# A delta-rule and expert kernel: a quarter of the first normalisation on ScalarE, base products held back, constants, drain and loads rearranged

### What does this kernel compute?

```python
mod = (_silu(L0_c) @ L0_wmod).reshape(L0_c.shape[0], 6, 1, -1)
sa, ca, ga, sb, cb, gb = (mod[:, 0], mod[:, 1], mod[:, 2], mod[:, 3], mod[:, 4], mod[:, 5])
ga = (2 * (ga >= 0) - 1) * jnp.maximum(jnp.abs(ga), 0.25)
gb = (2 * (gb >= 0) - 1) * jnp.maximum(jnp.abs(gb), 0.25)
h = _layernorm(x, axis=-1) * (1 + ca) + sa
x = x + ga * _L0_attn_ref(h, ...)   # chunked delta rule: gates, unit rows rk, solve with I + M, scan over 64-token chunks; returns h + o @ W_out.T
h = _layernorm(x, axis=-1) * (1 + cb) + sb
x = x + gb * _L0_ffn_ref(h, ...)    # one of 8 experts by argmax affinity: h + relu(layernorm(h) @ w1.T + b1) @ w2.T + b2, gated by sigmoid
return x
```

### What was edited?

- In `h_of`, tiles 3 and 7 of each piece of eight are normalised by ScalarE (`normalise_share`), as x times rstd plus an offset that VectorE computes first (`nm1`); VectorE does the other six and waits for ScalarE's two before it scales the piece.
- GpSimd's base products of the groups wait until a later piece has been normalised by VectorE (`s_n1`).
- The bounding of the last modulation rows (`bounded(5)`), the difference `gb_diff`, `w_out_ga`, and two constant rows move from the end of VectorE's front to its joins; the clears of `x_blk` move to GpSimd, ahead of its diagonal blocks.
- The three idle products of each of the last four steps of TensorE's scan are left out.
- SyncE reads the first rows of four tiles before it waits for the last scatters, waits for the last six scatters in the order of their chunks, and then issues four loads in a row; TensorE does the first expert's up product before the second tile's transpose.

```diff
@@ -159,8 +159,6 @@
         c_exp = sb("c_exp", [P, B])
         c_sig = sb("c_sig", [P, B])
         silu_bc = work[:, 1024:1024 + B * P].rearrange("p (b q) -> p b q", b=B)
-        g_mag = work[:, 2048:2048 + 2 * B * D]
-        g_sgn = work[:, 2560:2560 + 2 * B * D]
         w_write_sb = sb("w_write_sb", [P, D])
         w_gates_sb = sb("w_gates_sb", [P, 3])
         w_out_sb = sb("w_out_sb", [P, D])
@@ -178,6 +176,7 @@
         st = sb("st", [P, 8, 6])
         mv = sb("mv", [P, NT, 2])
         rstd = sb("rstd", [P, NT])
+        nm1 = sb("nm1", [P, NT])
         ss = sb("ss", [P, NT])
         rinv = sb("rinv", [P, NT])
         nrm = sb("nrm", [P, NT])
@@ -240,8 +239,12 @@
         s_ga = sem("ga_done")
         s_mods = sem("mods_done")
         s_nega = sem("exp_a_log_done")
+        s_xclear = sem("right_side_of_solve_cleared")
         s_var1 = sem("ln1_stats")
         s_rstd1 = sem("ln1_rstd")
+        s_nm1 = sem("ln1_offsets")
+        s_share = sem("share_normalised")
+        s_n1 = sem("pieces_normalised")
         s_h = sem("h_done")
         s_ss = sem("h_squares")
         s_rinv = sem("h_norms")
@@ -437,17 +440,24 @@
             sp.wait_ge(s_oTp, NCH)
             sp.dma_start(b2_bc, b2.partition_broadcast(P)).then_inc(s_b2, 16)
 
+            def first_row(k):
+                return sp.value_load(sched_i[0:1, bass.ds(k, 1)], min_val=0, max_val=E * REGION)
+
+            def load_from(r, u):
+                sp.dma_start(tile_rows[u], bucket[bass.ds(r, P), :]).then_inc(s_load[u], 16)
+
+            def load(k, u):
+                load_from(first_row(k), u)
+
             sp.wait_ge(s_blank, 32)
             sp.wait_ge(s_rows, 1)
-            for r in range(RING):
-                n_sc = len(range(r, NCH, RING)) * B
-                sp.wait_ge(s_sc[r], 16 * n_sc)
-
-            def load(k, u):
-                r = sp.value_load(sched_i[0:1, bass.ds(k, 1)], min_val=0, max_val=E * REGION)
-                sp.dma_start(tile_rows[u], bucket[bass.ds(r, P), :]).then_inc(s_load[u], 16)
-
-            for u in range(UNROLL):
+            firsts = [first_row(u) for u in range(4)]
+            for n in range(NCH - RING, NCH):
+                sp.wait_ge(s_sc[n % RING], 16 * B * (n // RING + 1))
+
+            for u in range(4):
+                load_from(firsts[u], u)
+            for u in range(4, UNROLL):
                 load(u, u)
 
             with sp.Fori(0, K_LOOP - UNROLL, UNROLL) as i:
@@ -520,6 +530,7 @@
             for g in range(NG):
                 ts = slice(4 * g, 4 * g + 4)
                 pool.wait_ge(s_h, g + 1)
+                pool.wait_ge(s_n1, min(g // 2 + 2, 4))
 
                 link(pool.tensor_tensor(wkbe_all[:, ts, :].rearrange("p (n b) d -> p n b d", b=B),
                                         h_all[:, ts, :].rearrange("p (n b) d -> p n b d", b=B), mod_rows(2), ALU.mult))
@@ -543,6 +554,11 @@
                     pool.wait_ge(s_mdiag, NQ * part + q + 1)
 
             pool.wait_ge(s_rke, NCH)
+            pool.wait_ge(s_mod, 2)
+            pool.memset(x_blk, 0.0).then_inc(s_xclear, 1)
+            pool.wait_ge(s_xclear, 1)
+            pool.memset(work[:, 1024:2048][:, 0:1024:Q + 1], 1.0).then_inc(s_xclear, 1)
+            pool.wait_ge(s_xclear, 2)
             diagonal_blocks(0, range(0, 4))
             diagonal_blocks(1, range(4, 8))
             pool.wait_ge(s_rkTp, NG)
@@ -630,6 +646,14 @@
                 link(act.activation(lntmp[:, ts], mv[:, ts, 1], ACT.Ln, bias=eps_t[:]))
                 act.activation(rstd[:, ts], lntmp[:, ts], ACT.Exp, scale=-0.5).then_inc(s_rstd1, 1)
 
+            def normalise_share(i):
+
+                act.wait_ge(s_nm1, i + 1)
+                for t in range(8 * i + 3, 8 * i + 8, 4):
+                    ins = act.activation(h_all[:, t, :], x_all[:, t, :], ACT.Identity, bias=nm1[:, t:t + 1],
+                                         scale=rstd[:, t:t + 1])
+                ins.then_inc(s_share, 1)
+
             def squares(i):
                 for g in (2 * i, 2 * i + 1):
                     act.wait_ge(s_h, g + 1)
@@ -660,8 +684,11 @@
 
             rstd1(0)
             rstd1(1)
+            normalise_share(0)
             for i in range(4):
                 squares(i)
+                if i < 3:
+                    normalise_share(i + 1)
                 if i >= 2:
                     rkT_copy(i - 1)
                 rk_of(i)
@@ -880,23 +907,33 @@
                 groups = (2 * i, 2 * i + 1)
                 hv = [h_all[:, 4 * g:4 * g + 4, :].rearrange("p (n b) d -> p n b d", b=B) for g in groups]
                 mod = [mods[:, m, :, :].unsqueeze(1).to_broadcast([P, 2, B, D]) for m in range(2)]
+                ts = slice(8 * i, 8 * i + 8)
+                dve.scalar_tensor_tensor(nm1[:, ts], mv[:, ts, 0], -1.0, rstd[:, ts], ALU.mult,
+                                         ALU.mult).then_inc(s_nm1, 1)
                 normed, scaled = [], []
                 for g in groups:
-                    for t in range(4 * g, 4 * g + 4):
+                    for t in range(4 * g, 4 * g + 3):
                         ins = dve.tensor_scalar(h_all[:, t, :], x_all[:, t, :], mv[:, t, 0:1], rstd[:, t:t + 1],
                                                 ALU.subtract, ALU.mult)
-                    normed.append(done(ins))
+                    if g == groups[0]:
+                        normed.append(done(ins))
+                    else:
+                        ins.then_inc(s_n1, 1)
+                dve.wait_ge(s_share, i + 1)
                 for j in range(2):
-                    after(normed[j])
+                    if j == 0:
+                        after(normed[j])
+                    else:
+                        dve.wait_ge(s_n1, i + 1)
                     scaled.append(done(dve.tensor_tensor(hv[j], hv[j], mod[1], ALU.mult)))
                 for j in range(2):
                     after(scaled[j])
                     dve.tensor_tensor(hv[j], hv[j], mod[0], ALU.add).then_inc(s_h, 1)
 
 
-            def bounded(m):
+            def bounded(m, scratch):
                 g = mods[:, m, :, :].rearrange("p b d -> p (b d)")
-                mag, sgn = g_mag[:, 0:B * D], g_sgn[:, 0:B * D]
+                mag, sgn = scratch[:, 0:B * D], scratch[:, B * D:2 * B * D]
                 dve.tensor_scalar(sgn, g, 0.0, 2.0, ALU.is_ge, ALU.mult)
                 link(dve.scalar_tensor_tensor(mag, g, -1.0, g, ALU.mult, ALU.max))
                 link(dve.tensor_scalar(mag, mag, 0.25, None, ALU.max))
@@ -919,7 +956,7 @@
                 ins = dve.tensor_copy(mods[:, 2, b, :], lo[:, 2 * P:3 * P])
             after(done(ins))
             h_of(0)
-            bounded(2).then_inc(s_ga, 1)
+            bounded(2, work[:, 2048:3072]).then_inc(s_ga, 1)
             ln1_stats(2)
             h_of(1)
             ln1_stats(3)
@@ -932,21 +969,10 @@
                 dve.tensor_scalar(mods[:, 4, b, :], hi[:, P:2 * P], 1.0, None, ALU.add)
                 ins = dve.tensor_copy(mods[:, 5, b, :], hi[:, 2 * P:3 * P])
             rows_there = done(ins)
-            dve.wait_ge(s_ga, 1)
             after(rows_there)
-            link(bounded(5))
-            dve.tensor_tensor(gb_diff[:], mods[:, 5, 1, :], mods[:, 5, 0, :], ALU.subtract)
             dve.wait_ge(s_w, 16 * N_SMALL)
             dve.wait_ge(s_const, N_CONST)
 
-            dve.tensor_tensor(w_out_ga[:], w_out_sb[:].unsqueeze(1).to_broadcast([P, B, D]), mods[:, 2, :, :],
-                              ALU.mult)
-            dve.tensor_scalar(region_bf[:], iota8[:], float(REGION), float(P), ALU.mult, ALU.add)
-            dve.tensor_scalar(rev8[:], iota8[:], -1.0, float(E), ALU.mult, ALU.add).then_inc(s_mods, 1)
-
-            dve.wait_ge(s_mod, 2)
-            link(dve.memset(x_blk, 0.0))
-            dve.memset(work[:, 1024:2048][:, 0:1024:Q + 1], 1.0)
             for g in (NG - 2, NG - 1):
                 dve.wait_ge(s_rkTp, g + 1)
                 dve.wait_ge(s_rkT, g)
@@ -1004,6 +1030,7 @@
                 ins = dve.tensor_copy(y_cmp[quad(q), ts, :], m_all[quad(q), ts, quad(q)])
             link(ins)
             dve.wait_ge(s_mdiag, 4 * NQ)
+            dve.wait_ge(s_xclear, 2)
             dve.transpose(m_blk, y_cmp[:].rearrange("p t j -> p j t")).then_inc(s_xinit, 1)
             dve.wait_ge(s_xinit, 1)
             solved = [None, None]
@@ -1038,6 +1065,9 @@
 
 
             dve.memset(S[:, 0, :, :], 0.0).then_inc(s_S, 1)
+            dve.wait_ge(s_ga, 1)
+            dve.tensor_tensor(w_out_ga[:], w_out_sb[:].unsqueeze(1).to_broadcast([P, B, D]), mods[:, 2, :, :],
+                              ALU.mult).then_inc(s_mods, 1)
 
 
             def join64_copy(k):
@@ -1059,8 +1089,14 @@
                 join64_copy(k)
                 if k < len(LATE_VB):
                     late_vb(LATE_VB[k])
-
-
+            dve.tensor_scalar(region_bf[:], iota8[:], float(REGION), float(P), ALU.mult, ALU.add)
+            dve.tensor_scalar(rev8[:], iota8[:], -1.0, float(E), ALU.mult, ALU.add)
```

(14 more changed lines are left out.)

### What did one profiled run look like?

One profiled execution on the slowest core, in us unless ns is written; L12 is line 12 of the kernel. 1 busy time (PEld: TensorE's weight loads), 2 busy tenths in 40 slices (PEclk: granted clock), 3 DMA queues, 4 the chain that ended last, 5 costly groups with the idle time before them and its releaser, 6 DMA issues.

```text
span 325.5 us, 8062 instructions
## 1 busy us (share of the span) xinstructions
PE 257.5 (79%) x2167; PEld 216.4 (66%) x2168; DVE 248.1 (76%) x979; ACT 209.4 (64%) x729; POOL 156.1 (48%) x234
## 2 busy tenths in 40 slices
PE   0868297599666768999999988476899999999960
PEld 0325276477555557899989888341499999989950
DVE  3899997468899962379999999966178777777860
ACT  2086674399799942558897686563477777677720
POOL 6065562487486010033476766787034444444450
PEclk9965659599999967999999999857899999999995
DMA  7720000000000250000012722143323233333200
GB/s 199 193 83 1 0 2 0 0 3 1 0 0 4 62 198 2 2 0 3 19 52 70 275 81 69 41 141 111 85 76 99 83 95 90 99 85 90 81 30 0
DMA packets 20211, 20.57 MB, mean 63 GB/s; under 512 B 7616, under 2 KB 18116, under 8 KB 19920
## 3 DMA queue, kind: packets, MB, share of 16 engines
q1 hardware_dynamic: 17392, 13.78, 15.3%
q0 software_dynamic: 2784, 6.37, 5.5%
HBM read 12.56 MB, written 8.01 MB: 63 GB/s over the span
## 4 chain that ended last, share of the span: by engine, by line
PE 43%; DVE 27%; ACT 14%; issue 7%; DMA 3%; POOL 1%; SPq 1%; ACTq 1%; DVEq 0%
PE bank L1648 11%; PE bank L1658 10%; DVE h_all L886 5%; PE bank L1430 2%; ACT kd_all L710 2%; ACT wkbe_all L708 2%; ACT vb_all L717 2%; DMA x_all<-x 2%; PE bank L1526 2%; PE bank L1365 2%; PE bank L1533 2%; DVE ring L1085 2%; DVE h_all L894 1%; DVE h_all L891 1%; DVE st L871 1%
## 5 line engine op out<-in xcount | busy, mean ns | idle before, releaser
L606 POOL DMA_INDIRECT out<-h_all,vb_all x39 | 38.2, 978 | 52.7 <-DVE h_all L1304 51.2
L1658 PE MATMUL bank<-m_all,h_all 128*128 x312 | 42.3, 278 | 2.6 <-ACT h_all L837 1.2
L1648 PE MATMUL bank<-vb_all,rk_all 128*128 128x128 f32 x312 | 43.3, 282 | 0.0
L1283 DVE TENSOR_SCALAR h_all<-bank,b_sb 128x128 f32<-128x128 f32 x78 | 23.9, 347 | 24.5 <-PE bank L1648 18.0
L1658 PEld LDWEIGHTS bank<-m_all,h_all 128*128 128x128 f32 x312 | 37.9, 191 | 4.7 <-issue 4.6
L1648 PEld LDWEIGHTS bank<-vb_all,rk_all 128*128 128x128 f32 x312 | 37.8, 191 | 0.1
L589 POOL DMA_INDIRECT bucket<-work,slot_i x32 | 32.0, 1001 | 8.0 <-issue 7.7
L1365 PE MATMUL bank<-ones_bf,ident_bf 128*128 128x512 bf16 x93 | 32.0, 493 | 4.6 <-DVE h_all L894 2.3
L580 POOL TENSOR_TENSOR ring<-ring,mods 128x256 f32<-128x256 f32 x16 | 11.6, 726 | 43.7 <-DVE ring L1085 43.7
L830 ACT ACTIVATE vb_all<-bank,ln_b_sb,ln_g_sb 128x128 f32<-128x128 f32 x39 | 17.9, 459 | 20.5 <-PE bank L1640 18.1
L826 ACT ACTIVATE rk_all<-rkT_all 128x512 f32 x39 | 24.5, 633 | 6.7 <-issue 6.3
(11 more groups left out here) (253 smaller groups left out, 821.2 us busy)
## 6 DMA issues: line engine op xcount, KB each, us to landing
vb_all<-bucket SPq DMA_DIRECT2D x39, 130.0 KB, 2.1
x_all<-x SPq DMA_DIRECT2D x8, 256.0 KB, 5.4
rkT_all<-w_t SPq DMA_DIRECT2D x1, 2048.0 KB, 7.6
m_all<-w_t SPq DMA_DIRECT2D x1, 2048.0 KB, 8.5
bucket<-blank SPq DMA_DIRECT2D x1, 1040.0 KB, 5.7
out<-h_all,vb_all POOLq DMA_INDIRECT x39, 2.3
bucket<-work,slot_i POOLq DMA_INDIRECT x32, 2.8
h_all<-b SPq DMA_DIRECT2D x1, 512.0 KB, 4.3
```

What stands on the lines that cost most here:

```text
L606: pool.indirect_dma_start(out=out_rows, out_offset=bass.IndirectOffsetOnAxis(ap=tile_rows[u][:, COL_ID:COL_ID + 1].bitcast(U32), axis=0), ...
L1283: ins = dve.tensor_scalar(hidT[u % 2][:, c * P:(c + 1) * P], bank[2 + u % 2][:, c * P:(c + 1) * P], b1_sb[:, c:][:, bass.ds(e // P, 1)], 0 ...
L1648: ins = pe.matmul(bank[2 + 2 * half + u % 2][:, at * P:(at + 1) * P], w1_tile[:, u % 4, c * P:(c + 1) * P], zT[u % 2], start=True, stop=True)
L1658: ins = pe.matmul(bank[6 + u % 2][:, 0:D], hidT[u % 2][:, c * P:(c + 1) * P], w2_rows[:, c * D:][:, bass.ds(e, D)], start=(c == 0), stop=( ...
```

### What were the times without the change?

| what | value |
|---|---|
| median time of 3 runs | 326.97 us (326.44 to 327.51) |
| the profiled execution's own time | 327.68 us |
| its span | 325.5 us |
| busy TensorE (products) | 257.5 us, 79% |
| busy VectorE | 248.1 us, 76% |
| busy ScalarE | 209.4 us, 64% |
| busy GpSimd | 156.1 us, 48% |
| chain that ended last, by engine | TensorE 43%, VectorE 27%, ScalarE 14%, issue 7%, DMA 3% |

### Did it help?

Run time went down by 0.66%.

| | before | after |
|---|---|---|
| median time | 326.97 us | 324.93 us |
| ratio, with its 95% interval | | 0.9934 (0.9909 to 0.996) |
| the profiled execution, and its span | 327.68, 325.5 us | 324.93, 323.0 us |
| granted TensorE clock over the span | 0.89 | 0.894 |

A forecast was written before the change was run, and what follows sets the result against it. VectorE was taken as full in the front, with ScalarE binding next near 48.7 us; -3.5 (front) + 0.9 (joins) - 0.2 (drain) - 1.2 (loads) made -4.0 us, or 323.0 us, range 320.6 to 325.6 us.

The forecast's parts named there:

- Front: From the first normalising operation to the last gate products: VectorE relieved until ScalarE binds, giving back about 3.5 us.
- the contention on the second piece: Front: normalising beside GpSimd's base products took 4.4 us for the second piece, against 2.14 us alone for the first.
- some 10 us back: Front: holding base products back and giving two of eight tiles to ScalarE returns VectorE some 10 us.
- ScalarE's last tiles at an end of 48.7 us: End of the front: ScalarE, with about 31 us of its own work from 17 us on, binds near 48.7 us.
- Constants: Joins: bounding the last modulation rows and three small operations now precede the first new value; about 0.9 us lost.
- the relief of VectorE's front: Front: moving the late constants and clears returns VectorE another 5 us, not all of it reaching the end.
- Drain: Up to the last scatter: taking out idle products gives only 0.2 us, as GpSimd sends scatters back to back.
- Loads and first tile: Expert stage start: earlier, closer tile loads, with the first expert product ahead of the second transpose, gain about 1.2 us.

### Why was the prediction right in direction and half off in size?

The forecast was 323.0 us, 4.0 us less than before; measured were 324.93 us, 2.0 us less (ratio 0.9934, 0.9909 to 0.996).

**Main cause.** The gain comes from holding GpSimd's base products back. With that one wait taken out and the rest of the change kept, the kernel took 326.54 us (0.9984, 0.9954 to 1.0014), no longer told apart from before. Without ScalarE's shares but with the products held back it took 324.98 us (0.9929, 0.989 to 0.9968), as fast as the whole change; with neither, 326.76 us (0.9989, 0.9951 to 1.0028). Two pairs thus give 1.6 and 1.8 us for the holding back, and 0.0 and 0.2 us for the shares. The intervals of the whole times just touch, but executions with the same granted clock over the span, 0.894 or 0.895, lie apart: the seven with the wait took 323.4 to 324.9 us, the four without it 325.6 to 327.0 us.

What the wait does is seen on the second piece: its normalising operations took 4.37 us for eight before the change and 1.62 us for six after it, 3.72 us for six with the wait out, 2.14 us for eight without shares. What ScalarE does behind that piece moves up with it. Its scaling of the last piece starts 33.9 us after the first normalising operation with the holding back alone, 34.6 us with both, 35.3 us with the shares alone, 36.1 us with neither, and 36.4 us before the change. The last gate products come 37.6, 38.2, 40.8 and 41.5 us after it (40.85 us before the change), but these distances are not the base products' doing alone. In the two traces without the wait the eight idle products ahead of the last transposes took 3.13 and 3.35 us at a granted clock of 0.58 and 0.55, in the two with it 1.89 us at 1.00; that is 1.2 to 1.5 of the 2.6 and 3.9 us. The kernel before had 1.00 there too, without the wait, so no run shows that the wait is what kept the clock up.

**Front, forecast -3.5 us, measured -2.7 us.** Of the 2.7 us, 1.8 us is that ScalarE's last scaling starts earlier, and 0.9 us lies behind it. The prediction read the contention on the second piece rightly and said that ScalarE would bind next. Three of its steps missed. First, it took the base products to be out of VectorE's way in all pieces and gave VectorE some 10 us back with the shares. They only moved one piece on: the third and the fourth piece still took 3.73 and 4.62 us for six tiles, and the normalising operations of the four pieces together went from 16.9 to 11.6 us. Second, it gave ScalarE's shares a part in the gain. They spare VectorE 1.6 us in the last piece (4.62 us against 6.22), but VectorE ends up idling 7.82 us there, and ScalarE, which now carries the chain, is charged for them: its scaling of the first piece starts 9.60 us after the first normalising operation, against 7.46 us without shares, as it first waits 1.91 us for the second piece's offsets. Third, it put ScalarE's last tiles at an end of 48.7 us, and they ended at 50.45. ScalarE stood 1.80 us waiting for TensorE's transposes of the third piece, which stood behind gate products and eight idle products at a granted clock of 0.50 (1.2 GHz), 3.57 us each. TensorE's list was left out of the sum. Taking those idle products out did not win the wait back: the front grew to 39.57 us, as TensorE then stayed at 0.50 until 50 us.

**Constants, forecast +0.9 us, measured +0.88 us.** Seven small operations stand between the last join copy and the first new value, 2.57 us apart in place of 1.69. With the constants computed in the front the distance was 1.72 us, which shows the cause. The other half of that move, the relief of VectorE's front, gave about 0.6 us: VectorE's last copies start 0.83 us after TensorE's last transposes do, and 1.42 us before the change, when they stood behind the constants and clears. With the constants back in the front it was 2.34 us, since they run beside base products there. The move thus about pays for itself, and on the whole time no run tells it from zero.

**Drain, forecast -0.2 us, measured -0.19 us** between first new value and last scatter. That the two agree is luck: the stretch also holds the scan, and took 97.5 to 100.2 us in the traces of the six variants, which all have the same code there. No run puts the idle products back alone. GpSimd sends its last scatters 1.28 us apart before and after, so TensorE's last four idle groups were probably off the path.

**Loads and first tile, forecast -1.2 us: the step that failed, in sign (+0.29 us).** The loads did leave 0.72 us sooner after the last scatter's start (3.13 us against 3.85), and the first transpose came 0.5 us sooner after it (5.61 us against 6.12). More it could hardly be, as the transpose now follows TensorE's 18 idle products without a wait, where before it waited 0.44 us for the load: in the variant without shares, where these products took 6.71 us in place of 5.87, it came 6.44 us after the scatter's start. But from the first transpose to the first down product it is 4.21 us in place of 3.41. The prediction counted putting the first up product ahead of the second transpose as a gain. The down product waits for both tiles in TensorE's list, and the new order makes a round trip of each: transpose, ScalarE's 0.46 us copy, up products, then the next transpose, 1.98 us a tile. In six traces with the new order this distance is 4.19 to 4.24 us, and with the old order put back in the changed kernel it was 3.34 us: the order costs 0.8 to 0.9 us, more than the early loads give.

**What was not forecast.** From the first down product to the last output write the kernel is 0.6 us shorter (80.69 us against 81.31). All six variants show 80.7 to 80.9 us, the one with the old order among them, so neither that order nor the front makes it. Nor do the four loads issued in a row, at the start: the first six output writes come at the same distances in both kernels, to 0.03 us. The difference arises at the seventh tile of each round of eight, where the kernel before needs 0.1 to 0.3 us more each time (2.57 us against 2.29 in the second round). The code of these rounds is the same in both kernels, and the cause stays open.

The measured terms, +0.1 -2.7 -0.2 +0.9 -0.2 +0.3 -0.6, make the 2.4 us between the last output writes of the two profiled executions, and 2.0 us between the medians.

### What carries over to other kernels?

When two engines slow each other down, first try keeping the patient one away from the critical one by a wait: here that one line gave 1.6 to 1.8 us, and splitting the work over a third engine added nothing to it that could be measured. The wait only moves the collision: look for the piece that it lands on. Before handing work to an engine, ask whether it carries the chain once the old bottleneck is gone, and where in its list the new work will wait. And when a step is put "earlier" in an in-order list, write down what it pushes back: a round trip through another engine placed between two independent ones serialises them. Before a distance in one trace is booked as a gain, see how far the same distance moves between kernels with the same code there.

### What did the runs show of the hardware that was not expected?

**GpSimd is blocked by VectorE's two-input operations.** In the changed kernel a base product that starts while VectorE multiplies and adds takes 3.36 us, not 1.27. The timelines of GpSimd and of VectorE:

```profile
22.91 3.36 POOL L535 TENSOR_TENSOR wkbe_all<-h_all,mods 128x512 f32<-128x512 f32 x1 [16.41 <-DVE h_all L916]
```

```profile
22.64 1.28 DVE L928 TENSOR_TENSOR h_all<-h_all,mods 128x512 f32<-128x512 f32 x2
23.84 1.28 DVE L931 TENSOR_TENSOR h_all<-h_all,mods 128x512 f32<-128x512 f32 x2
```

It ends at 26.27 us, 1.15 us after the last of the four at 25.12, so it ran once they were through, and they kept their 0.6 us each. The same happens in the third and fourth piece, with 3.40 and 3.39 us. The Trainium skill, "SBUF — State Buffer", section "SBUF: two separate sides", says that the pair of ports that both engines share is an exclusive lock for a whole instruction, taken also by VectorE operations with two SBUF inputs against a GpSimd operation that reads SBUF; by this rule one of the two stands still while the other runs, and the trace agrees. Here GpSimd's operation waited for four VectorE operations in a row and did not get in between them. VectorE's normalising operations, with one tensor input, are the losers in the other direction: 0.27 us each alone, 0.62 us in the third piece and 0.77 us in the fourth, while GpSimd's base products beside them keep their 1.27 us or nearly so.

**The same front takes a different time by how the clock falls.** In two kernels whose front has the same code, the gate products of the second piece took 3.57 us at a granted clock of 0.50 and 2.46 us at 0.85 (38 to 40 us), and the front 38.16 and 37.20 us. A difference of under 1 us between single traces in this stretch says nothing. The scan shows it more plainly. From the first new value to the last scatter one kernel took 97.48 us with a granted clock of 1.00 in the first ten microseconds, four variants and the kernels before and after 98.8 to 99.2 us with 0.83, and one 100.20 us with 0.67.

**Idle products can earn more than they cost.** Eight of them cost 3.57 us on TensorE and held ScalarE up 1.80 us. Without them TensorE stayed at a granted clock of 0.50 from 44 to 50 us (0.67 and then 1.00 with them), and the kernel took 326.43 us (0.9986, 0.9956 to 1.0016) against 324.93 us.
